# A decoder's memory stage: VectorE's two dependent chains cut into runs and set between its copies

**Trace summary.** How to read it: one execution, slowest core, us unless ns; L and a number is a source line. 1 busy time by engine, 2 the same in 40 slices (tenths; PEclk the granted TensorE clock), 3 DMA queues, 4 the chain that set the end, 5 groups by cost and what they waited for, 6 DMA issues and landing times.

```text
span 1965.3 us, 31515 instructions
## 1 busy us (share of the span) xinstructions
PE 1630.9 (83%) x10409; PEld 1246.5 (63%) x10409; DVE 999.8 (51%) x3257; ACT 699.6 (36%) x1678; POOL 526.8 (27%) x619
## 2 busy tenths in 40 slices
PE   2899867999745999919899999989997588886899
PEld 1566544666433666618888888888886355555688
DVE  2788826888641000163544454445443378884444
ACT  1455444555411211202333333333332255554222
POOL 3466523555342110100101011011000255653000
PEclk9899978999957999968999999999998699996899
DMA  5222513222311332330000000000000332210000
GB/s 141 72 65 66 166 65 78 74 70 61 99 50 48 126 103 88 136 115 1 1 1 1 2 1 1 2 1 1 1 1 1 91 77 71 70 46 1 11 16 16
DMA packets 139973, 100.14 MB, mean 51 GB/s; under 512 B 21670, under 2 KB 133347, under 8 KB 139568
## 3 DMA queue, kind: packets, MB, share of 16 engines
q1 hardware_dynamic: 132544, 89.93, 16.1%
q0 software_dynamic: 3072, 7.45, 1.0%
q10 hardware_dynamic: 4208, 0.86, 0.2%
HBM read 42.11 MB, written 18.91 MB: 31 GB/s over the span
## 4 chain that ended last, share of the span: by engine, by line
PE 65%; DVE 13%; issue 8%; ACT 5%; POOL 3%; DMA 3%; SPq 2%; ACTq 1%; DVEq 0%; POOLq 0%
PE bank L974 6%; PE bank L986 6%; PE bank L511 4%; PE bank L1383 3%; PE bank L1591 3%; PE bank L1601 3%; PE bank L605 3%; PE bank L1351 3%; PE bank L624 3%; PE bank L1288 3%; PE bank L549 3%; PE bank L1326 2%; DVE inverse L380 2%; PE bank L563 2%; SPq L461 2%
## 5 line engine op out<-in xcount | busy, mean ns | idle before, releaser
L432 POOL TENSOR_TENSOR psums<-arena 128x256 f32<-128x256 f32 x384 | 282.2, 743 | 258.0 <-ACT arena L712 254.2
L712 ACT ACTIVATE arena<-bank 128x512 f32<-128x512 f32 (+1 forms) x384 | 210.6, 562 | 282.3 <-PE bank L563 260.8
L1253 POOL TENSOR_TENSOR arena<-arena,ones 128x256 f32<-128x256 f32 x64 | 56.5, 883 | 588.3 <-ACT arena L1474 588.3
L549 PE MATMUL bank<-arena 96*128 96x256 bf16 (+1 forms) x768 | 146.8, 276 | 55.7 <-DMA arena<-q_part 31.8
L563 PE MATMUL bank<-arena 98*128 98x256 bf16 (+1 forms) x768 | 142.2, 266 | 0.7 <-ACT arena L712 0.4
L549 PEld LDWEIGHTS bank<-arena 96*128 96x128 bf16 x768 | 55.7, 100 | 133.2 <-DMA arena<-q_part 35.1
L1288 PE MATMUL bank<-ctxs,arena 128*128 128x256 f32 (+1 forms) x512 | 120.4, 359 | 2.8 <-DVE arena L1170 2.1
L362 DVE CUSTOM_DVE_ANT_0 masked<-bank,kmask 128x256 bf16<-128x256 f32 x256 | 95.7, 419 | 41.0 <-PE bank L549 40.7
L974 PE MATMUL bank<-oT,arena 128*128 128x512 f32 x256 | 113.4, 602 | 1.0 <-ACT oT L1003 1.0
L986 PE MATMUL bank<-arena 128*128 128x256 f32 x512 | 112.6, 380 | 0.7 <-ACT arena L1010 0.7
L1161 DVE TENSOR_TENSOR arena<-bank,C 128x192 f32<-128x192 f32 x128 | 45.8, 358 | 126.2 <-PE bank L1314 121.4
(11 more groups left out here) (305 smaller groups left out, 3574.7 us busy)
## 6 DMA issues: line engine op xcount, KB each, us to landing
arena<-k_part SPq DMA_DIRECT2D x288, 64.0 KB, 2.4
arena<-q_part SPq DMA_DIRECT2D x288, 64.0 KB, 2.4
arena<-in_L_ffn_w SPq DMA_DIRECT2D x16, 1024.0 KB, 7.8
xe_rows<-arena SPq DMA_DIRECT2D x16, 257.0 KB, 5.1
arena<-xe_rows SPq DMA_DIRECT2D x16, 257.0 KB, 8.6
out_rows<-arena SPq DMA_DIRECT2D x4, 1024.0 KB, 10.4
ctxs<-in_ctx SPq DMA_DIRECT2D x16, 256.0 KB, 3.4
arena<-out_rows SPq DMA_DIRECT2D x16, 256.0 KB, 6.0
```

The costliest lines, as they stand in the source:

```text
L432: nc.gpsimd.tensor_tensor(psums[:, i % 8, :], probsT[:, i % 8, 0, :], probsT[:, i % 8, 1, :], ALU.add).then_inc(s_ps, 1)
L549: last = nc.tensor.matmul(bank[i % 2][:, j * cols:(j + 1) * cols], qS[0:STACK, g % 2, head_of(i), j * P:(j + 1) * P], kS[0:STACK, g % 2, h ...
L712: nc.scalar.activation(to, frm, ACT.Exp).then_inc(s_ex, 1)
```

**Starting point.**

- median of 3 runs (range): 1974.75 us (1970.77 to 1976.4)
- the profiled execution, and its span: 1967.04 us, 1965.3 us
- busy: TensorE, VectorE, ScalarE, GpSimd: 83%, 51%, 36%, 27% of the span
- mean granted TensorE clock, whole span: 0.917
- idle time of TensorE before L1313 that a copy of L1170 ended: 35.7 us, 16 times

**Reference program.**

```python
def _L1_attn_ref(seq, ...):
    ...
    lr = sigmoid(einsum('bnd,dh->bhn', ss, w_step)) * MAX_LR
    mom_gate = sigmoid(einsum('bnd,dh->bhn', cmean, w_mom))
    decay = sigmoid(einsum('bnd,dh->bhn', cmean, w_decay))
    ...
    momentum = _assoc_scan(mom_gate, surprise)
    updates = _assoc_scan(1.0 - decay, momentum)
    ...
    vals = _rmsnorm(vals) * (mh_gamma + 1.0)      # 8 heads of 128
    gate = sigmoid(einsum('bnd,dh->bhn', sr, w_gate))[..., None]
    vals = vals * gate
    out = vals.reshape(b, n, h * dh) @ w_combine
```

**Patch.** Both functions take the number of a part, and give out only the links of that part: `scale_values` in two parts of 7 links, `gates` in three parts of 7, 7 and 6. In a step they stand behind the copy of the keys and ahead of the weighing of the reads (L1161 for A1): the parts of `scale_values` in steps 1 and 2, those of `gates` in steps 5, 6 and 7. The product over all values becomes four products over two heads each, one in each of the steps 2 to 5, between the copy of the read values and `dHT`. TensorE waits for each product by itself, ahead of turning its two heads. In the step behind the last batch the chain stands as before, with the four products behind it.

```diff
-            def gates(b, par):
-                dve.wait_ge(s_gt, at(b, 2, 2))
+            def gates(b, par, part=None):
+                if part in (None, 0):
+                    dve.wait_ge(s_gt, at(b, 2, 2))
                 done = [0]
-                def glink(ins):
+                def glink(engine_op, *args):
                     done[0] += 1
-                    ins.then_inc(s_gd, 1)
-                    dve.wait_ge(s_gd, at(b, NG, done[0]))
+                    if part is None or (done[0] - 1) // GATE_RUN == part:
+                        engine_op(*args).then_inc(s_gd, 1)
+                        dve.wait_ge(s_gd, at(b, NG, done[0]))
...
+            SCALE_RUN = NS // 2
+            GATE_RUN = 7
...
-                flat = vals[:, par].rearrange("p j h d -> p (j h) d")
-                nc.vector.tensor_tensor(flat, flat, rms[:].unsqueeze(2).broadcast_to([P, TJ * MH, MD]), ALU.mult).then_inc(s_vs, 1)
+            def scale_pair(b, par, u):
+                dve.wait_ge(s_sl, at(b, NS, NS))
+                two_heads = vals[:, par, :, 2 * u:2 * u + 2, :]
+                factor = rms[:].rearrange("p (j h) -> p j h", j=TJ)[:, :, 2 * u:2 * u + 2]
+                nc.vector.tensor_tensor(two_heads, two_heads, factor.unsqueeze(3).broadcast_to([P, TJ, 2, MD]), ALU.mult).then_inc(s_vs, 1)
...
                     if after:
                         copy_keys(*after)
+                    if prev and now and 1 <= i < 3:
+                        scale_values(b - 1, 1 - par, i - 1)
+                    if nxt and 5 <= i < 8:
+                        gates(b + 1, 1 - par, i - 5)
                     if before:
                         weigh_reads(*before)
...
                     if before:
                         copy_values(*before)
+                    if prev and now and 2 <= i < 6:
+                        scale_pair(b - 1, 1 - par, i - 2)
...
-                    if prev and i == 1:
-                        scale_values(b - 1, 1 - par)
-                    if nxt and i == 5:
-                        gates(b + 1, 1 - par)
...
             def values_transposes(b, u, par, nxt):
+                pe.wait_ge(s_vs, at(b, 4, u + 1))
                 if u == 0:
-                    pe.wait_ge(s_vs, at(b, 1, 1))
```

More of the change, by code:

```diff
@@ new lines, in glink @@
+                    if part is None or (done[0] - 1) // GATE_RUN == part:
+                        engine_op(*args).then_inc(s_gd, 1)
+                        dve.wait_ge(s_gd, at(b, NG, done[0]))
+                glink(nc.vector.tensor_scalar, rate[:], tsg[:, :, 0:MH], 1.0, -MAX_LR / MD, ALU.add, ALU.mult)
+                glink(nc.vector.tensor_scalar, gate[:, par], tsg[:, :, MH:2 * MH], 1.0, 0.5, ALU.add, ALU.mult)
+                glink(nc.vector.tensor_scalar, mom[:], tm[:, :, 0:MH], 0.5, 0.5, ALU.mult, ALU.add)
@@ L1148, in gates @@
+                glink(nc.vector.tensor_scalar, keep[:], tm[:, :, MH:2 * MH], -0.5, 0.5, ALU.mult, ALU.add)
+                glink(nc.vector.tensor_tensor, start[:], own[:].unsqueeze(3).broadcast_to([P, TJ, NC, MH]),
+                                              rate[:].unsqueeze(2).broadcast_to([P, TJ, NC, MH]), ALU.mult)
                 c1 = C1[:, par]
-                glink(nc.vector.tensor_copy(mrun[:], start[:, :, 0, :]))
-                glink(nc.vector.tensor_copy(c1[:, :, 0, :], start[:, :, 0, :]))
+                glink(nc.vector.tensor_copy, mrun[:], start[:, :, 0, :])
@@ L1151, in gates @@
+                glink(nc.vector.tensor_copy, c1[:, :, 0, :], start[:, :, 0, :])
                 for t in range(1, NC):
-                    glink(nc.vector.tensor_tensor(mrun[:], mrun[:], mom[:, t, :].unsqueeze(1).broadcast_to([P, TJ, MH]), ALU.mult))
-                    glink(nc.vector.tensor_tensor(mrun[:], mrun[:], start[:, :, t, :], ALU.add))
-                    glink(nc.vector.tensor_tensor(c1[:, :, t, :], c1[:, :, t - 1, :], keep[:, t, :].unsqueeze(1).broadcast_to([P, TJ, MH]), ALU.mult))
@@ L1155, in gates @@
-                    glink(nc.vector.tensor_tensor(c1[:, :, t, :], c1[:, :, t, :], mrun[:], ALU.add))
-                glink(nc.vector.tensor_scalar(C0[:, par], c1, -0.5, None, ALU.mult))
+                    glink(nc.vector.tensor_tensor, mrun[:], mrun[:], mom[:, t, :].unsqueeze(1).broadcast_to([P, TJ, MH]), ALU.mult)
+                    glink(nc.vector.tensor_tensor, mrun[:], mrun[:], start[:, :, t, :], ALU.add)
+                    glink(nc.vector.tensor_tensor, c1[:, :, t, :], c1[:, :, t - 1, :], keep[:, t, :].unsqueeze(1).broadcast_to([P, TJ, MH]), ALU.mult)
@@ L1157, in gates @@
+                    glink(nc.vector.tensor_tensor, c1[:, :, t, :], c1[:, :, t, :], mrun[:], ALU.add)
+                glink(nc.vector.tensor_scalar, C0[:, par], c1, -0.5, None, ALU.mult)
                 assert done[0] == NG
@@ L1173, in memory_dve, with scale_values, slink @@
             NS = 4 + 9 + 1
-            def scale_values(b, par):
-                dve.wait_ge(m_sq, at(b, TJ * MH, TJ * MH))
+            SCALE_RUN = NS // 2
+            GATE_RUN = 7
+            def scale_values(b, par, part=None):
+                if part in (None, 0):
+                    dve.wait_ge(m_sq, at(b, TJ * MH, TJ * MH))
                 done = [0]
-                def slink(ins):
+                def slink(engine_op, *args):
                     done[0] += 1
-                    ins.then_inc(s_sl, 1)
-                    dve.wait_ge(s_sl, at(b, NS, done[0]))
+                    if part is None or (done[0] - 1) // SCALE_RUN == part:
+                        engine_op(*args).then_inc(s_sl, 1)
+                        dve.wait_ge(s_sl, at(b, NS, done[0]))
@@ L1183, in scale_values @@
                 I32 = mybir.dt.int32
[L1184 to L1187, removed]
+                slink(nc.vector.tensor_scalar, rms_h[:], ssq[:, par].rearrange("p j h -> p (j h)"), 1.0 / MD, RMS_EPS, ALU.mult, ALU.add)
@@ L1188, in scale_values @@
+                slink(nc.vector.tensor_scalar, rms[:].bitcast(I32), rms_h[:].bitcast(I32), 1, None, ALU.logical_shift_right)
+                slink(nc.vector.tensor_scalar, rms[:].bitcast(I32), rms[:].bitcast(I32), -1.0, float(0x5F3759DF), ALU.mult, ALU.add)
+                slink(nc.vector.tensor_scalar, rms_h[:], rms_h[:], -0.5, None, ALU.mult)
                 for _ in range(3):
-                    slink(nc.vector.tensor_tensor(rms_t[:], rms[:], rms[:], ALU.mult))
-                    slink(nc.vector.tensor_tensor(rms_t[:], rms_t[:], rms_h[:], ALU.mult))
@@ L1191, in scale_values @@
-                    slink(nc.vector.scalar_tensor_tensor(rms[:], rms_t[:], 1.5, rms[:], ALU.add, ALU.mult))
-                slink(nc.vector.tensor_tensor(rms[:], rms[:], gate[:, par].rearrange("p j h -> p (j h)"), ALU.mult))
+                    slink(nc.vector.tensor_tensor, rms_t[:], rms[:], rms[:], ALU.mult)
+                    slink(nc.vector.tensor_tensor, rms_t[:], rms_t[:], rms_h[:], ALU.mult)
+                    slink(nc.vector.scalar_tensor_tensor, rms[:], rms_t[:], 1.5, rms[:], ALU.add, ALU.mult)
@@ L1193, in scale_values @@
+                slink(nc.vector.tensor_tensor, rms[:], rms[:], gate[:, par].rearrange("p j h -> p (j h)"), ALU.mult)
                 assert done[0] == NS
-                flat = vals[:, par].rearrange("p j h d -> p (j h) d")
-                nc.vector.tensor_tensor(flat, flat, rms[:].unsqueeze(2).broadcast_to([P, TJ * MH, MD]), ALU.mult).then_inc(s_vs, 1)
+            def scale_pair(b, par, u):
[3 more added lines that the diff above has]
+                nc.vector.tensor_tensor(two_heads, two_heads, factor.unsqueeze(3).broadcast_to([P, TJ, 2, MD]), ALU.mult).then_inc(s_vs, 1)
@@ L1241, in step @@
                     scale_values(b - 1, 1 - par)
+                    for u in range(4):
+                        scale_pair(b - 1, 1 - par, u)
                     add_residual(b - 1)
```

**Forecast.** TensorE sets the time, except for two waits per batch, both on the path: 29 us idle, 10 to 12 us slow clock and 1.5 us at the end, less 2 us, take some 40 us off 1974.75: 1935 us, range 1925 to 1948.

**Effect.** Change in run time: -2.9%.

The changed kernel takes 1917.38 us (median of 4 runs, 1914.64 to 1919.75) beside 1974.15 us for the kernel before (4 runs, 1970.77 to 1976.4): a ratio of 0.9713, with a 95% interval of 0.9694 to 0.9733. That is 2.9% faster, 56.8 us by the medians. The two profiled executions differ by less, 1967.04 to 1917.25 us, 49.8 us.

What follows compares the result with a forecast made beforehand.

Steps and rivals of the forecast that it cites:

- Where it acts, and that it is on the path: TensorE's waits for the next keys' copy, 2.25 us in step 2 and 1.92 us in step 6, set the end.
- The fit of the runs: Between keys' copy and weighing of reads: seven links, 1.51 us, fit a 2.44 us gap with some 0.9 us spare.
- The way to the other side: Runs and products delay weighing and dHT about 1 us in all eight steps; time near 1990 us; 0.02 for slower.
- Idle time: TensorE's waits in steps 2 and 6: seven batches with 2.25 + 1.92 us make 29 us saved.
- The clock behind the waits: Behind step 2's wait: granted clock 0.67 for 5.2 us, about 1.7 us lost per batch; 12 us, or about 10.
- the longer one: TensorE's wait of 2.25 us in step 2, behind the norm and its product.
- The later `dHT`: Four products stand ahead of dHT: at most 0.3 us charged per batch, 2 us in the sum.
- The end of the stage: Behind the last batch the first product frees TensorE earlier, worth 1.5 us.

**Why the prediction was right in its direction and 18 us short.**

**The main cause of the measured outcome.** Twice in a batch VectorE did about 5 us of dependent work (the norm's chain with its product 5.2 us, the gates' chain 4.7 us) ahead of the copy of the next head's keys, and TensorE stood still for about 2 us until the copy landed. The chains were cut into runs of six or seven links and set into gaps in which VectorE had only waited for TensorE (2.44 us where one was read), and the product was cut in four and spread over the four steps behind. So they no longer delay it: TensorE's idle time for the copy fell from 35.7 to 4.1 us, and the 4.1 us are two waits elsewhere in the stage that the kernel before had as well. Behind 10 of the 14 waits that went, the granted clock also fell, at about 1.65 us each. With the old kernel's waits kept and filled with eight matmuls each, whose results nobody reads, it took 1952.1 us beside 1971.4 us, so the falls alone are worth 19 us (13 to 25) of the 57 us.

**Where it acts, and that it is on the path: right.** The prediction said that both waits set the end. The changed kernel takes 1917.4 us; with the gates alone moved back it took 1941.2 us, with the norm and its product alone moved back 1944.3 us.

**The fit of the runs: right.** Seven links were to take 1.51 us and leave 0.9 us of the gap. The first run of the norm takes 1.66 us, and behind it VectorE still waits 0.66 us for TensorE. A quarter of the product takes 0.68 us, not 0.57 us. The way to the other side that the prediction named, runs and products that delay the rest of every step by 1 us, did not come about: the weighing of the reads still waits for TensorE, and the wait for `dHT` is the one below.

**Idle time, 29 us forecast: nearly right.** The trace gives 31.6 us (35.7 less 4.1).

**The clock behind the waits: the step that failed.** The prediction said "the longer one costs twice" and charged falls to the norm's wait alone, 10 to 12 us; the gates' wait got none, since in the one batch that was read the clock was full behind it. That batch was one of two exceptions. In the traced execution of the kernel before, the clock fell behind 5 of 7 waits of either kind, so five falls behind the gates, 8 us, had been put at nothing. Ten falls before and one after (behind one of the two waits that stayed) are nine times 1.65 us, 15 us net. By the median times, with the waits filled, the term is 19 us. With the gates moved into their gaps and the norm's chain and product left at the end of step 1, the kernel still gained 27.1 us, twice the 7 x 1.92 = 13 us of idle time that the prediction had for the gates.

The Trainium skill, "TensorE: Matmul & The Clock Gate", in the section "What's actually happening", says that the hardware sets the clock gate "based on how busy the PE has been recently". By that it does not matter which engine TensorE waits for. The traces agree: the share of falls was 5 of 7 behind either chain, and filling the waits, with their ends where they were, took the falls from 10 of 14 to none.

**The later `dHT`, 2 us charged: too much.** TensorE's wait for it is 0.3 us in all, as other matmuls stand between.

**The end of the stage, 1.5 us: right.** Behind the last batch, from TensorE's last matmul of the reads' block to its first combining one, the time fell from 14.28 to 12.93 us.

**What the sum leaves open.** By the two traces the terms are 31.6 + 15 + 1.4 - 0.3 = 47.7 us, of 49.8 us between these executions. Another 1.2 us is a wait of TensorE, mostly for ScalarE, of 7.6 us before and 6.4 us now; some 0.9 us stay open. The other 7 us of the timed 56.8 us are the base that the prediction started from. It read its terms in an execution of 1967.04 us and took them off a median of 1974.75 us. The executions of the kernel before differ in mean granted clock: the traced one had 0.917, seven other executions 0.910 to 0.916, the highest clock with the shortest time (1966.39 us) and the lowest with the longest (1978.11 us). With the waits filled, the traced execution (1952.53 us) and the median (1952.12 us) agree, and the four executions lie within 4 us, against 12 us for the seven of the kernel before: this part went with the waits too. Falls behind all 14 waits in place of 10 would add 4 x 1.65 = 6.6 us. That the missing time is such falls is argued from the mean clocks and not shown: no single wait of an untraced execution was seen. Measured by term against the 40 us that were forecast, the clock gave 7 to 9 us more by the median times (3 to 5 us by the traces), the idle time 2.6 us and the later `dHT` 1.7 us.

**What to carry to other kernels.**

A chain of small dependent instructions costs what it delays, not what it takes: look for the instruction behind it that another engine needs, and for a gap elsewhere in which its engine only waits, and cut the chain to the length of that gap. A wait of TensorE is to be priced with the clock behind it, in every batch and not in the one that happens to be on the screen; count the long and short steps over the whole stage before a fall is charged or left out. Cutting a long instruction brought nothing here, where TensorE had enough of its own work to cover it: with the runs in their gaps and the product left in one piece, at the end of the step behind, the kernel took 1916.4 us, beside 1917.4 us with four pieces.

**What the runs showed of the hardware.**

Behind 10 of the 14 waits of TensorE that the two chains caused, 1.91 to 3.47 us long, the granted clock of the next 5.2 us was 0.67, so part of them ran at 1.2 GHz; behind the other four it was 1.00. The length of the wait does not tell them apart: 1.91 us had a fall behind it, and 1.92 us in the next batch none; 2.39 us had one once and none twice. What decides between them was not tried. And work that nobody needs made the kernel faster: 27.3 us of extra busy time of TensorE, put where it had stood still, took 19.3 us off the time.
